# Storing the patch table block by block in 27 transfers, instead of whole in three

## The edit

The 13 blocks are stored one by one. For each block SyncE waits until it is whole and issues two transfers, of partitions 0 to 111 and 112 to 122; behind the second block a third one stores the two patches of the last partition. That makes 27 transfers. The same bytes go to the same places, and the gather and the end of the program wait for all 27.

```diff
-            sp.wait_ge(patch_whole, PER)
-            for p0, p1 in WIDE:
-                sp.dma_start(table[p0 * PER:p1 * PER, :].rearrange("(p k) d -> p k d", k=PER),
-                             CT[p0:p1, :, 0:D]).then_inc(table_stored, 16)
-            sp.dma_start(table[FULL * PER:NPATCH, :].rearrange("(p k) d -> p k d", k=REST),
-                         CT[FULL:PP, 0:REST, 0:D]).then_inc(table_stored, 16)
+            table_rows = table[0:FULL * PER, :].rearrange("(p k) d -> p k d", k=PER)
+            for k in range(PER):
+                sp.wait_ge(patch_whole, k + 1)
+                for p0, p1 in WIDE:
+                    sp.dma_start(table_rows[p0:p1, k, :], CT[p0:p1, k, 0:D]).then_inc(table_stored, 16)
+                if k == REST - 1:
+                    sp.dma_start(table[FULL * PER:NPATCH, :].rearrange("(p k) d -> p k d", k=REST),
+                                 CT[FULL:PP, 0:REST, 0:D]).then_inc(table_stored, 16)
...
-            sp.wait_ge(table_stored, 48)
+            sp.wait_ge(table_stored, 16 * (2 * PER + 1))
...
                 elif kind == "gather":
-                    pool.wait_ge(table_stored, 48)
+                    pool.wait_ge(table_stored, 16 * (2 * PER + 1))
```

## What the kernel has to compute

```python
x = x + attention(ln(x))          # causal, one head of width 256, softmax
x = x + depool(ln(x), ctx_2048, patch_lens)
x = x + ffn(ln(x))                # fp8-rounded 256 x 256 matmul, bias

def depool(embeds, patch_embeds, patch_lens):
    h = rmsnorm(embeds, g_res) @ W_in.T + b_in
    p = rmsnorm(patch_embeds, g_init)[..., :256]        # 1601 patches of 512
    s = scan over patches: s[i] = a * s[i-1] + b * p[i] # 1601 x 256
    boundary = zeros(2048); boundary[cumsum(patch_lens) - 1] = 1
    plug = clip(cumsum(boundary) - 1, 0, 1600)
    return s[plug] + h                                  # a gather of rows of s
```

## Baseline

| what | before |
|---|---|
| median of three runs | 239.71 us |
| the profiled execution | 237.99 us, span 236.3 us |
| busy share: TensorE, VectorE, GpSimd, ScalarE | 85%, 73%, 61%, 48% |
| mean granted TensorE clock | 0.918 |
| bias adds of the 13 blocks on GpSimd (L632), first and last start | 75.4 us, 93.9 us |
| issue of the three table stores, 1456 KB, 143 KB and 2 KB | 0.71, 1.42 and 1.25 us, from 94.67 us |

### Its profile

The page is one execution under the profiler, slowest core; times in us unless marked ns, Lnnn a source line. Parts: engine busy times, 40 slices in busy tenths (PEclk is TensorE's granted clock), DMA queues, the critical chain, the costliest instruction groups (busy, mean ns, idle before and its releaser), DMA issues.

```text
span 236.3 us, 4717 instructions
## 1 busy us (share of the span) xinstructions
PE 200.4 (85%) x1477; PEld 178.6 (76%) x1477; DVE 172.9 (73%) x537; ACT 112.5 (48%) x255; POOL 144.1 (61%) x245
## 2 busy tenths in 40 slices
PE   8999929693789999980899999899999999999821
PEld 8998817692669998870799788798979899798810
DVE  2645469468969988605648899989899788877663
ACT  2434776987075355203524354473445734656221
POOL 8461359991323674034844889888887957938540
PEclk9999985798579999997599999999999999999985
DMA  5999810000000000720110011011101100100100
GB/s 157 321 322 251 98 53 1 3 0 0 0 0 3 1 1 3 232 67 1 47 44 3 25 44 44 25 44 46 47 22 47 46 24 26 37 29 25 44 22 22
DMA packets 10143, 13.17 MB, mean 56 GB/s; under 512 B 1994, under 2 KB 9483, under 8 KB 9996
## 3 DMA queue, kind: packets, MB, share of 16 engines
q1 hardware_dynamic: 8200, 10.51, 16.6%
q0 software_dynamic: 832, 2.10, 2.7%
q10 hardware_dynamic: 1088, 0.27, 0.6%
HBM read 9.14 MB, written 3.74 MB: 55 GB/s over the span
## 4 chain that ended last, share of the span: by engine, by line
PE 42%; DVE 12%; issue 8%; POOL 5%; ACT 2%; DMA 1%; SPq 1%; POOLq 0%; DVEq 0%; ACTq 0%
PE O_B L785 6%; PE O_B L786 6%; PE O_B L787 5%; PE S_B L785 4%; PE S_B L787 4%; PE S_B L786 4%; PE T_B L888 4%; PE Q_B L935 1%; DVE CT L985 1%; DVE stats L966 1%; DVE SC L1059 1%; PE Y_B L785 1%; DVE CT L1116 1%; DMA patch_table<-CT 1%; DVE X L1075 1%
## 5 line engine op out<-in xcount | busy, mean ns | idle before, releaser
L785 PE MATMUL O_B<-V,PT_h 128*128 128x258 f32 x136 | 41.5, 305 | 0.5 <-issue 0.4
L786 PE MATMUL O_B<-V,PT_h 128*128 128x258 f32 x136 | 39.5, 291 | 0.0
L787 PE MATMUL O_B<-V,PT_l 128*128 128x258 f32 x136 | 39.1, 288 | 0.0
L715 ACT ACTIVATE PT_h<-T_B 128x512 fp32r<-128x512 f32 (+3 forms) x40 | 21.1, 532 | 23.7 <-PE T_B L888 23.2
L785 PE MATMUL S_B<-XT_h,GT_h 128*128 128x512 f32 (+3 forms) x80 | 31.5, 394 | 0.0
L787 PE MATMUL S_B<-XT_h,GT_l 128*128 128x512 f32 (+3 forms) x80 | 29.6, 370 | 0.0
L786 PE MATMUL S_B<-XT_l,GT_h 128*128 128x512 f32 (+3 forms) x80 | 29.6, 369 | 0.0
L1059 DVE TENSOR_SCALAR_CACHE_REDUCE SC<-S_B,row_term 128x512 f32<-128x512 f32 (+3 forms) x40 | 26.3, 665 | 2.2 <-PE S_B L880 1.1
L785 PEld LDWEIGHTS O_B<-V,PT_h 128*128 128x128 f32 x136 | 26.7, 196 | 1.3 <-DVE PT_l L1036 0.6
L1036 DVE TENSOR_TENSOR PT_l<-T_B,PT_h 128x512 fp32r<-128x512 f32 (+3 forms) x40 | 24.0, 600 | 4.8 <-ACT PT_h L715 4.5
L787 PEld LDWEIGHTS O_B<-V,PT_l 128*128 128x128 f32 x136 | 26.9, 198 | 0.0
(11 more groups left out here) (192 smaller groups left out, 539.3 us busy)
## 6 DMA issues: line engine op xcount, KB each, us to landing
CT<-in_ctx_dram SPq DMA_DIRECT2D x1, 2912.0 KB
out_dram<-X SPq DMA_DIRECT2D x16, 128.0 KB, 1.7
X<-in_x_dram SPq DMA_DIRECT2D x3, 512.0 KB, 7.9
patch_table<-CT SPq DMA_DIRECT2D x1, 1456.0 KB
X<-in_x_dram SPq DMA_DIRECT2D x4, 128.0 KB, 3.0
CT<-in_ctx_dram SPq DMA_DIRECT2D x1, 286.0 KB
SC<-in_L_attn_Wq_dram ACTq DMA_DIRECT2D x1, 256.0 KB, 5.2
SC<-in_L_attn_Wk_dram SPq DMA_DIRECT2D x1, 256.0 KB, 5.2
```

Source lines behind the costliest of these rows:

```text
L715: act.activation(PT_h[:, k % PT_SLOTS, 0:w], T_B[n % T_BANKS][:, 0:w], ACT.Copy).then_inc(t_high, 1)
L785: pe.matmul(ps, st_h, mv_h, start=first, stop=False)
L786: pe.matmul(ps, st_h, mv_l, start=False, stop=False)
L787: return pe.matmul(ps, st_l, mv_h, start=False, stop=last)
```

## Expected

TensorE was taken to bound this part, idling for the first gather. 6.4 us of idle time plus 3.0 us of clock gave 9.4 us at most, taken as 7.2: 239.7 - 7.2 = 232.5 us, range 229.5 to 236.5.

## Timing with the edit

Change in run time: -3.1%.

The new kernel takes 232.09 us (median of four runs, 230.81 to 233.25), the kernel before on the same chip 240.18 us. The ratio is 0.9687, 95% interval 0.9601 to 0.9773, which is 7.5 us of 240.18. Ratios leave disturbed executions out and medians do not, so the two can differ a little.

A forecast was written before the change was run, and what follows sets the result against it.

The forecast's parts named there:

- The time of the gather: First gather on GpSimd: the table whole at about 97.0 us, the gather starting at 97.5 us, 6.4 us earlier.
- allowance: Margin before GpSimd's first gather, between the table whole at about 97.0 us and the gather starting at 97.5 us.
- The queue: Store queue: 27 issues at 1.25 us need 34 us, gather near 112 us, kernel about 248 us; slower by over 1%: 0.03.
- The clock: TensorE behind its wait: if the granted clock stays at 1.00 instead of 0.56 over 6.85 us, 3.0 us come back.
- The discount: Whole kernel: of 9.4 us at most, some goes again to VectorE's work and later tiles' waits, so 7.2 us was taken.
- ceiling: Largest gain for the kernel, 9.4 us: TensorE's idle time shrinking by 6.4 us plus 3.0 us of lost clock.
- The first reason: TensorE's former idle stretch: VectorE's 4.13 us of work there must then run beside TensorE, taking back some gain; no separate size.
- The second: Later tiles: they have waits of their own, which take back some of the gain; no separate size given.

## Review

### Why the prediction was right, and where a term was mis-sized

The prediction was 232.5 us with a range of 229.5 to 236.5; the kernel takes 232.09 us.

- **The main cause** is that the first gather can start 6.5 us earlier, counted from the last block. Only the last block's 123 KB, instead of 1601 KB, are stored behind the last block, so GpSimd's wait for the table falls from 9.29 to 2.79 us. TensorE's next step, the quantised rows of the first tile, hangs on that gather; its idle time falls from 7.83 to 1.45 us. With the 27 transfers all issued behind the last block the wait was 13.06 us and the kernel took 242.79 us, against 239.34 us for the kernel before. With the early transfers kept but the gather held back by additions on GpSimd it took 238.80 us, again against 239.34. So it is the time of the gather that counts, and neither small transfers as such nor, within 1.2 us, a quieter memory.
- **The time of the gather** was forecast from the stores of the output, which take 0.33 us to issue and 1.7 us to land: 97.5 us on the clock of the profile before. It came at 98.72 us in an execution that ran 1.29 us late, which is 97.43 us. The forecast held 0.5 us of allowance without a row for it. That covered two small misses: the last two issues ended 0.75 us behind the last block and not 0.66, and the table was seen whole 2.04 us later and not 1.7. Of idle TensorE 1.4 us were forecast, and 1.45 us measured.
- **The queue**, the strongest way to a slower kernel, did not stand in the way. It was priced at 1.25 us for an issue, what a 2 KB store behind two large ones had taken, and a kernel of 248 us. The issues of the 26 block transfers took 0.304 to 0.391 us each, and the last one ended 0.75 us behind the last block.
- **The clock** was priced at 3.0 us, all of the time that the half clock took in the 6.85 us behind the wait. It is worth 2.10 us between the two traces. With the gather as late as ever but TensorE kept busy by 128 matmuls, the clock stayed at 1.00, and the first to the last of these steps of TensorE, one for each tile, took 115.90 us, as in the new kernel, against 118.00 us before. Most of the missing 0.9 us is a wait for VectorE: at full clock TensorE catches up with it and stands for 0.79 us at the next product with V, a wait that the slow clock had hidden. In traces of four changed kernels in which the clock fell, the same stretch took 117.02 to 117.60 us, 1.1 to 1.7 us more than 115.90, so 2.10 us is the upper end of what the fall cost.
- **The discount** was the mis-sized step. From a ceiling of 9.4 us, 6.4 us of idle time and 3.0 us of clock, the prediction took off 2.2 us, for VectorE's work that must now run beside TensorE and for waits of later tiles; no row gave the size. Between the two traces, counted from the last block, 8.48 us were gained: 6.38 us of idle time and 2.10 us of clock. So only 0.9 us went, and they are the 0.9 us of the clock. The first reason was right in kind, as the 0.79 us show. The second was not seen: the waits of later tiles are as long as before (4.63 us at the last tile in both), and nothing is given back there. That the median lies within 0.5 us of the forecast is in part luck: the ratio says 7.5 us, and its interval, 5.5 to 9.6 us, does not tell the forecast 7.2 us from the 8.48 us of the traces.

### What to carry to other kernels

Where a consumer waits for a whole buffer in memory and its parts are produced over time, read from the trace what is left to store behind the last part: here the wait followed those bytes (9.29 us at 1601 KB, 5.35 at 738 KB, 2.79 at 123 KB, in two or three transfers). Splitting costs throughput, 13.06 us against 9.29 when all 27 transfers were issued at once. It paid here because the queue kept up with the parts: a block became whole every 1.5 us, and its two issues took 0.37 us each. A stall of TensorE can cost more than its length, here by up to 2.10 us of clock: look at the granted clock behind it, and at who becomes the next to be waited for at full clock.

### What the runs showed of the hardware

The granted clock showed two levels around this wait, 1.00 and 0.50, that is 2.4 and 1.2 GHz. There is one trace of each kernel. The clock fell to 0.50 during or behind idle stretches of TensorE of 11.81 us (all 27 transfers behind the last block), 7.83 us (the kernel before), 7.02 us (the gather held back), 3.98 us (the store in two portions) and also 2.44 us (96 matmuls added in the wait). It did not fall with 1.45 us (the new kernel) and 0.67 us (128 matmuls added). Behind each of these last three stretches TensorE worked for 1.4 us and then stood for some 0.8 us more. The fall can come after the work is back: in the trace with 2.44 us of idle the clock was still 1.00 in the first 1.25 us of work.

A longer stretch did not cost more clock. From the first to the last of TensorE's steps on the quantised rows the kernel with 3.98 us of idle time took 117.60 us (110.81 to 228.41), the one with 7.83 us 118.00 us and the one with 11.81 us 117.06 us (117.35 to 234.41), against 115.90 us where the clock did not fall.

The time of an issue on the SyncE queue did not follow its size. In the new kernel the block transfers of 112 KB and 11 KB took 0.304 to 0.391 us, and the one of 2 KB took 0.663 us; in the kernel before the stores of 1456 KB, 143 KB and 2 KB took 0.71, 1.42 and 1.25 us.
